# Two attention layers on one core: maxima 40 units ahead, rows placed to match, and a reordered prologue

### What is the reference?

```python
def layer(x):                                   # twice, with other weights
    xn = group_norm(x)                          # 32 groups, then scale and shift
    q, k, v = split(w_qkv @ xn + b_qkv)         # 8 heads x 32 channels, 1024 positions
    m = einsum('bhcs,bhct->bhst', q, k) / sqrt(32)
    a = einsum('bhst,bhct->bhcs', softmax(m), v)
    return x + w_proj @ a + b_proj
```

### What does the change do?

The lead of the maxima goes from 36 to 40 units, and the rows move within the slot from unit 3 to unit 7 of each group of 8. SyncE loads five rows instead of four before slot 0. In the prologue the q parts are staged by SyncE's queue and the k parts by ScalarE's; statistics of the second image, the second projection, its low parts and the normalisation of the second image change places.

```diff
-LEAD = 4
+LEAD = 8
 AHEAD = NT * HG + LEAD
-ROWS_AT = 3
+ROWS_AT = 7
+START_QK, START_LOW = 6, 2
 # SyncE, prologue
+            sp.wait_ge(qkl_done, NH)
             for h in range(HG):
-                stage_head(0, 0, h)
-            for e in range(HG):
+                for r, part in enumerate(("qh", "qh", "ql")):
+                    sp.dma_start(qs[0][HD * r:HD * (r + 1), h, :].bitcast(F32),
+                                 stage[part][HD * h:HD * (h + 1), :].bitcast(F32)).then_inc(staged[h], 16)
+            for e in range(AHEAD // MAX_GROUP):
                 load_row(e, 0, e)
 # TensorE, prologue
+            pe.wait_ge(gm_done, 1)
+            group_stats(1, ps_v)
             for r in range(4):
                 pe.wait_ge(qkl_done, r + 1)
                 for t in range(2):
                     project_v(0, r, t, start_banks[r])
-            pe.wait_ge(gm_done, 1)
-            group_stats(1, ps_v)
             pe.wait_ge(v_done, 4)
-            pe.wait_ge(ones_row_set, 2)
             for w in range(AHEAD):
                 scores_for_max(-1, 1, w - AHEAD + UNITS)
-                if w % MAX_GROUP == 0 and w // MAX_GROUP < 4:
+                if w % MAX_GROUP == START_QK and w // MAX_GROUP < 4:
                     ...
+            pe.wait_ge(ones_row_set, 2)
 # ScalarE, prologue
-            for part in range(CT * NH):
-                normalise(1, 1, part)
+            act.wait_ge(qkl_done, 4)
+            for h in range(HG):
+                for r, part in enumerate(("kh", "kl", "kh")):
+                    act.dma_start(ks[0][HD * r:HD * (r + 1), h, :].bitcast(F32),
+                                  stage[part][HD * h:HD * (h + 1), :].bitcast(F32)).then_inc(staged[h], 16)
             for r in range(4):
                 qk_high(1, 1, 0, r)
+                normalise(1, 1, r)
 # VectorE, prologue
             add_quarters(0)
+            for part in range(CT * NH):
+                channel_stats(1, 1, part)
+            add_quarters(1)
             for r in range(4):
                 qk_low(0, 0, 0, r, start_banks[r])
             ...
-            for part in range(CT * NH):
-                channel_stats(1, 1, part)
-            add_quarters(1)
             for w in range(AHEAD):
                 max_unit(-1, w - AHEAD + UNITS)
-                if w % MAX_GROUP == 2 and w // MAX_GROUP < 4:
-                    qk_low(1, 1, 0, w // MAX_GROUP)
+                if w % MAX_GROUP == START_LOW and w >= MAX_GROUP:
+                    qk_low(1, 1, 0, w // MAX_GROUP - 1)
 # GpSimd, prologue: the second image's mean_square and scale_and_shift
 # now stand ahead of the two memsets of the row of ones
```

More of the change, by code:

```diff
@@ L887, in _ @@
             scale_and_shift(0, 0)
+            mean_square(1)
+            scale_and_shift(1, 1)
             for b in range(2):
@@ L891, in _ @@
                 pool.wait_ge(ones_row_set, b + 1)
-            mean_square(1)
-            scale_and_shift(1, 1)
             run_slots(pool, slot)
```

### What did one profiled run look like?

How to read it: one execution, slowest core, us unless ns; L and a number is a source line. 1 busy time by engine, 2 the same in 40 slices (tenths; PEclk the granted TensorE clock), 3 DMA queues, 4 the chain that set the end, 5 groups by cost and what they waited for, 6 DMA issues and landing times.

```text
span 2234.9 us, 41842 instructions
## 1 busy us (share of the span) xinstructions
PE 2123.1 (95%) x10552; PEld 1156.9 (52%) x10552; DVE 1700.2 (76%) x2896; ACT 1243.4 (56%) x2321; POOL 1790.2 (80%) x567
## 2 busy tenths in 40 slices
PE   5999999999999999999999999999999999999998
PEld 2455555555555555455554555545455554555542
DVE  3788777787877778777877878877787787878872
ACT  2455656565555655555555555655556555565554
POOL 2498788797887988878987888978889788889885
PEclk8899999999999999999999999999999999999999
DMA  4332233422233332233312334322343222433210
GB/s 120 58 95 43 50 81 76 97 57 63 59 71 97 77 79 49 47 96 95 93 37 56 89 77 95 67 49 59 77 96 77 54 58 62 96 77 76 52 44 20
DMA packets 208771, 157.53 MB, mean 70 GB/s; under 512 B 166528, under 2 KB 166784, under 8 KB 208512
## 3 DMA queue, kind: packets, MB, share of 16 engines
q1 hardware_dynamic: 208512, 154.48, 30.2%
HBM read 36.39 MB, written 16.78 MB: 24 GB/s over the span
## 4 chain that ended last, share of the span: by engine, by line
PE 64%; SPq 23%; issue 4%; DMA 3%; POOL 3%; DVE 2%; ACT 1%; ACTq 0%; DVEq 0%; POOLq 0%
PE ps_t L390 16%; PE ps_v L436 15%; PE ps_m L415 14%; SPq L284 13%; PE ps_d L458 10%; SPq L294 7%; PE ps_m L450 4%; PE ps_d L473 4%; DMA qs<-neg_max 3%; POOL acc L870 2%; SPq L257 1%; DVE raw_max L702 1%; DVE stage_kl L719 1%; DVE res L769 1%; SPq L266 1%
## 5 line engine op out<-in xcount | busy, mean ns | idle before, releaser
L625 ACT ACTIVATE pt<-ps_t 128x512 f32<-128x512 f32 x2048 | 1114.5, 599 | 918.2 <-PE ps_t L390 909.8
L702 DVE TENSOR_REDUCE raw_max<-ps_m 128x1 f32<-128x512 f32 x2048 | 1318.2, 685 | 397.9 <-PE ps_m L415 391.8
L870 POOL TENSOR_TENSOR acc<-acc,pt 128x2048 f32<-128x2048 f32 x317 | 1450.0, 4574 | 33.0 <-POOL gn_c L855 5.5
L415 PE MATMUL ps_m<-ks,qs 96*128 96x512 f32 x2048 | 997.0, 488 | 8.0 <-DVE raw_max L702 7.4
L390 PE MATMUL ps_t<-qs,ks 97*128 97x512 f32 x2048 | 853.0, 418 | 77.1 <-DMA qs<-neg_max 55.7
L390 PEld LDWEIGHTS ps_t<-qs,ks 97*128 97x128 f32 x2048 | 393.0, 192 | 467.0 <-issue 194.6
L870 POOL TENSOR_TENSOR acc<-pt 128x2048 f32<-128x2048 f32 x64 | 292.5, 4570 | 352.6 <-ACT pt L625 352.6
L436 PE MATMUL ps_v<-pt,v 128*32 128x512 f32 x4096 | 511.7, 618 | 0.0
L415 PEld LDWEIGHTS ps_m<-ks,qs 96*128 96x128 f32 x2048 | 395.3, 193 | 175.3 <-DVE raw_max L702 93.6
L458 PE MATMUL ps_d<-xn,wq 128*128 128x512 f32 x500 | 267.8, 620 | 5.8 <-ACT xn L657 5.8
L436 PEld LDWEIGHTS ps_v<-pt,v 128*32 128x32 f32 x4096 | 115.9, 111 | 270.2 <-issue 206.6
(11 more groups left out here) (49 smaller groups left out, 533.9 us busy)
## 6 DMA issues: line engine op xcount, KB each, us to landing
ks<-stage_kh SPq DMA_DIRECT2D x256, 128.0 KB, 2.4
qs<-stage_qh SPq DMA_DIRECT2D x256, 128.0 KB, 2.4
ks<-stage_kl SPq DMA_DIRECT2D x128, 128.0 KB, 2.4
qs<-stage_ql SPq DMA_DIRECT2D x128, 128.0 KB, 2.5
qs<-neg_max SPq DMA_DIRECT2D x1024, 0.5 KB, 2.0
xn<-x_dram SPq DMA_DIRECT2D x16, 512.0 KB, 4.1
res<-x_dram SPq DMA_DIRECT2D x16, 512.0 KB, 4.2
between<-res SPq DMA_DIRECT2D x32, 256.0 KB, 2.1
```

The costliest lines, as they stand in the source:

```text
L415: pe.matmul(ps_m[max_bank(u)][:, :], qs[b][0:KROWS, h, c:c + P], ks[b][0:KROWS, h, kf * HALF:(kf + 1) * HALF], start=True, stop=True).then ...
L625: act.activation(pt[t % 4][:, h, :], ps_t[score_bank(s.g, u)][:, :], ACT.Exp, scale=SCALE).then_inc(exp_done, 1)
L702: dve.tensor_reduce(raw_max[:, e % 2, t, kf:kf + 1], ps_m[max_bank(u)][:, :], AX.X, ALU.max)\
L870: pool.tensor_tensor(acc[hf][:, :, :], a[:, :, :], pt[t % 4][:, :, :], ALU.add).then_inc(pool_added, 1)
```

### How fast was the old version?

| what | before |
|---|---|
| median of 3 runs (lowest, highest) | 2239.12 us (2229.6, 2244.59) |
| the profiled execution: own time, span | 2236.67 us, 2234.9 us |
| busy: PE, DVE, ACT, POOL | 2123.1 (95%), 1700.2 (76%), 1243.4 (56%), 1790.2 us (80%) |
| mean granted TensorE clock | 0.974 |
| L702 maximum on DVE, mean of 2048 | 685 ns |
| L719 low part of q or k on DVE, mean | 751 ns |
| L710 negated maxima on DVE, mean | 161 ns |
| L870 addition on POOL, mean of 317 | 4574 ns |
| stages and rows on SyncE's queue, from issue to landing | 2.4 us, 2.0 us |

### What happened to the run time?

Run time went down by 4.1%.

| | before | after |
|---|---|---|
| median (lowest to highest) | 2240.55 us (2229.6 to 2244.59), 4 runs | 2146.44 us (2142.32 to 2152.67), 4 runs |
| ratio of after to before, 95% interval | | 0.959 (0.9544 to 0.9635) |
| span of the profiled execution | 2234.9 us | 2140.5 us |
| mean granted clock | 0.974 | 0.99 |

The change made the kernel 94 us faster. These are lines of the two pages: the chain of waits before, then the busy time and the chain after. TensorE is now busy for 98% of the span, and SyncE's queue, which held 23% of the chain before, is down to 0%. (L395 is the score matmul, L390 before; L420 the matmul for a maximum, L415 before.)

What follows compares the result with a forecast made beforehand. TensorE was taken to bound the steady part, stalling in nearly every slot for the fourth head's row of negated maxima. 2239 - 100 (55 waits, 45 clock) - 10 (prologue) = 2129 us; predicted 2130, range 2112 to 2165.

Steps and rivals of the forecast that it cites:

- the row passes the store and the staging, and its wait goes: In the slots: the fourth head's row is issued ahead of the third store and fourth head's staging, removing 55 us of waits.
- land about 6 units before its use: In the slots: by the row durations the fourth head's row lands about 6 units early, also where the next image loads.
- TensorE then runs through, no other engine takes over: Inside a slot: nothing else waits; TensorE was busy 53.9 of 53.9 us, VectorE 45.5 and GpSimd 49.2.
- each wait also costs 1.7 us of lower clock: After each row wait: clock 0.61 to 0.66 for 4.65 us, about 48 us in 29 or 30 slots; 45 us go.
- The last slot, which was said to gain nothing: Last slot: held by GpSimd's additions, so it gains nothing.
- slot 0 starts near 64 us instead of 75: Prologue: maxima start near 33 us and work takes about 31 us, so slot 0 starts about 10 us earlier.
- the queue's total load is what is late: SyncE's queue: 46 transfers' load, not order, is late; stalls move to staging, 2250 us; slower by over 1% given 0.02.

### Why was the prediction right, and where its sizes were off?

**The main cause.** In nearly every slot TensorE stood still for one small transfer, the row of negated maxima of the fourth head. It was late because SyncE's single queue issued it behind six staging transfers for the next slot, which nobody needed yet. Ahead of these stood, in every second slot, a store that waits for the output projection, and in the others loads. The change issues the row before that staging. Waits for rows fell from 55.7 us in 30 places to 2.9 us in one. With only the rows put back at their old place in the queue, and the longer lead kept, the kernel took 2230.99 us and waited 53.0 us for rows. With only the row moved ahead of the staging, still behind the third store or the loads, and nothing else changed in the kernel before, it took 2150.7 us, a ratio of 0.9624; the full change had 0.959.

**Predicted: the row passes the store and the staging, and its wait goes (55 us).** Right. In the two profiles it is worth 55.7 - 2.9 = 52.8 us. The forecast read one wait, with a store ahead of the row, and took it for nearly every slot; the store is there in every second one. It had the row land about 6 units before its use. From the issue of the row's last transfer and 2.0 us to landing, an estimate, it landed 3.2 to 4.5 us before its first matmul in slots 1 to 30 (the row issued from 997.16 was used at 1004.31), and a unit takes 1.0 us on average.

**Predicted: TensorE then runs through, no other engine takes over.** Right. A stretch of 128.2 us after has TensorE busy for 128.14 us, with VectorE at 106.15 and GpSimd at 112.27 us. The chain of waits is 94% TensorE. The last slot, which was said to gain nothing, took 76.4 us before and 76.3 after.

**Predicted: each wait also costs 1.7 us of lower clock, 48 us in all, of which 45 go.** This is the term that was mis-sized. The mechanism is there, but not after every wait. The forecast took what followed one wait, which ended at 1053.75 us (4.65 us at a clock of about 0.64, so 1.7 us lost), for the rule. Of the 28 waits of over 0.9 us for a row in the profile of before, 16 were followed by a drop of the clock to its lower level, 1.2 GHz, and 12 were not. This one, which ended at 1188.47, was not (windows of the kernel before; the granted clock is the third number from the end):

```profile
1186.80:1188.47 1.67, 0.08 (x1) 0.00 (x0) 1.60 (x3) 0.48 (x1) 1.67 (x1) 1.00 0.09 1
1188.47:1190.80 2.33, 2.33 (x18) 0.71 (x18) 0.85 (x2) 0.60 (x1) 0.35 (x1) 1.00 0.32 120
1190.80:1193.10 2.30, 2.30 (x12) 1.44 (x8) 1.23 (x2) 1.58 (x4) 0.00 (x0) 1.00 0.10 1
```

What the clock cost can be estimated from its mean: (1 - 0.974) x 2234.9 = 58 us before and (1 - 0.99) x 2140.5 = 21 us after, so 37 us less. Of these, 9 us lie in the first 110 us, where the mean clock went from 0.84 to 0.92, and about 28 us behind them. The forecast had 45.

Not all of the 28 us belong to the waits for rows. In the profile of before TensorE also has six waits of 2.4 to 2.8 us with no releaser, and the clock fell after all six. After the change it fell after one of five. At 1.7 us each that is about 8 us, and no run ties it to the change: with only the row moved ahead of the staging, the clock fell after five of six. As far as the runs show, these 8 us are luck, and about 20 us of clock belong to the rows. The profiled execution after was also the fastest of its kernel, 2142.32 us against a median of 2146.44.

The Trainium skill, page "TensorE: Matmul & The Clock Gate", section "HAM oscillation — how this bites in real kernels", describes a loop in which a wait for a DMA of about 3 to 5 us puts the clock down again in every pass. This trace agrees that waits for a DMA do it. The waits here were shorter, 1.3 to 3.0 us, and 16 of 28 did.

**Predicted: slot 0 starts near 64 us instead of 75 (10 us).** Right in kind and too large. Its first score matmul came at 68.40 instead of 74.92 us, 6.5 us sooner. The start of the maxima was right (VectorE began at 34.02 us, forecast near 33). The forecast then added up VectorE's work, 31 us for 40 maxima and three low parts; it took 34 us, and four low parts of 0.75 us ran in it. The forecast also left out that each second projection stands in TensorE's order ahead of the next maxima. Two of the four ran at half clock, and VectorE stood still behind them for 2.98 and 2.43 us (timeline of VectorE after: start, length, instruction, and in brackets the idle time before it):

```profile
54.63 0.69 DVE L713 TENSOR_REDUCE raw_max<-ps_m 128x1 f32<-128x512 f32 x1 [2.98 <-PE ps_m L420]
...
62.80 0.69 DVE L713 TENSOR_REDUCE raw_max<-ps_m 128x1 f32<-128x512 f32 x1 [2.43 <-PE ps_m L420]
```

Windows around three of these projections after the change. The first is at full clock and holds nine matmuls in 3.44 us; the others, at 0.50 and 0.54, hold six, four of them the projection's:

```profile
36.56:40.00 3.44, 3.12 (x9) 1.62 (x9) 2.66 (x6) 0.00 (x0) 0.00 (x0) 1.00 0.70 156
50.55:54.10 3.55, 3.55 (x6) 1.48 (x5) 1.10 (x2) 0.00 (x0) 0.00 (x0) 0.50 0.02 5
59.11:62.50 3.39, 3.39 (x6) 1.46 (x5) 1.26 (x3) 0.00 (x0) 0.00 (x0) 0.54 0.00 0
```

With the new prologue alone the kernel took 2227.68 us, a ratio of 0.9971 (0.9945 to 0.9996).

**The sum.** The parts are 52.8 us of waits, 28 us of clock behind 110 us and 6.5 us of prologue, together 87 us. The two profiles differ by 94.4 us. Smaller waits of TensorE for other things account for 4 of the rest (15.4 and 4.7 us before, 12.9 and 3.3 after). The clock in the first 35 us of slot 0 accounts for the other 3: it was 0.86 before (74.92 to 110.00) and 0.94 after (68.40 to 103.48). The forecast had 110 us: 55, 45 and 10.

**Predicted as the strongest other outcome: the queue's total load is what is late.** It fell. The same transfers in another order were enough, and moving the row ahead of the staging left their number as it was. The load still matters in another way. In a slot with loads the kernel before issued 46 transfers one behind the other, from 1089.32 to 1119.5 us, with nothing that held the queue up for long; that is 30 us, at about 0.65 us for each. The late row was the last of them. So in these slots the row was late by the number of transfers ahead of it, and not by a store. The Trainium skill, page "DMA: Bandwidth & Descriptors", section "Issuing engines are not separate DMA queues", calls the time to start a DMA "usually small relative to the DMA itself". The trace differs for these small transfers: a row's four issues took 2.5 us, and each landed 2.0 us after it was issued.

**What the longer lead itself brings** can't be told from zero here. With the rows at their old place and the new prologue, the kernel took 2230.99 us with the lead of 40 (a ratio of 0.9988, 0.996 to 1.0015) and 2227.68 us with the lead of 36 (0.9971, 0.9945 to 0.9996). What it does bring is slack. With only the row moved ahead and the lead of 36, the row landed 0.1 to 1.2 us before its use in slots 1 to 30, by the same estimate that gives 3.2 to 4.5 us for the full change. The row-first order with the new prologue and the old lead wasn't tried; the two ratios multiplied, 0.9624 x 0.9971, would give 0.960, an estimate, where the full change has 0.959.

### What carries over to other kernels?

When an engine waits for a small DMA, read the issuing queue's timeline upwards from that transfer: what stands ahead of it and isn't urgent, and what there waits for something else. Moving the urgent transfer ahead can be worth more than producing its data sooner, and it is one line. A cost read behind one or two stalls, such as a lower clock, has to be counted over all of them before it is multiplied.

### What did the runs show of the hardware that was not expected?

- The clock falls after some short waits of TensorE and not after others of like length: a wait of 1.61 us was followed by a clock of 0.67, one of 1.59 us by 1.00. What tells them apart stays open.
- Five waits of TensorE of 2.4 to 2.8 us with no releaser ("issue") come about 260 us apart, once in four slots, which is one pass of the kernel's loop; they were there before the change as well. Two of them, and the one row wait that is left, in TensorE's timeline after the change:

```profile
643.56 0.49 PE L395 MATMUL ps_t<-qs,ks 97*128 97x512 f32 x1 [2.42 <-issue]
...
902.88 0.79 PE L395 MATMUL ps_t<-qs,ks 97*128 97x512 f32 x1 [2.87 <-DMA qs<-neg_max]
...
1164.60 0.71 PE L395 MATMUL ps_t<-qs,ks 97*128 97x512 f32 x1 [2.59 <-issue]
```

  The remaining row wait falls on such a boundary too, where SyncE leaves its first loop; its cause wasn't tested. The Trainium skill, page "Runtime: NRT & Kernel Launch", section "Instruction fetch mechanics", says that a taken branch to code outside the fetched window stalls until the code is fetched. The place of these waits fits; no run here isolates it.
- With SyncE and ScalarE staging at the same time, ScalarE's transfers of 128 KB landed 5.1 us after issue (median in the prologue) and SyncE's 3.0 to 3.6 us, against 2.4 to 2.5 us for the same kind when SyncE's queue issued them alone. The 24 transfers still went out sooner, in 12.5 us, from 23.68 to 36.15, instead of 15.3 us from 26.52 to 41.78.
